# A graph network's first stage: when an array is cleared, and which queue carries the first tiles' rows

**Profiler page.** One profiled execution on the slowest core, in us unless ns is written; L12 is line 12 of the kernel. 1 busy time (PEld: TensorE's weight loads), 2 busy tenths in 40 slices (PEclk: granted clock), 3 DMA queues, 4 the chain that ended last, 5 costly groups with the idle time before them and its releaser, 6 DMA issues. The chain is left out here.

```text
span 2240.1 us, 51311 instructions
## 1 busy us (share of the span) xinstructions
PE 2033.8 (91%) x13516; PEld 1882.7 (84%) x13516; DVE 1533.3 (68%) x3255; ACT 1051.7 (47%) x2630; POOL 1512.0 (67%) x1586
## 2 busy tenths in 40 slices
PE   6699999999999999999798788987897888998997
PEld 6699999999999999999798577776776777877886
DVE  6689999999999999999575444454444444544444
ACT  2478878888888888888566011111111111111111
POOL 3477777777777777777000777777777777777774
PEclk9899999999999999999899565577556555556555
DMA  7855555555555555554232333333333233323332
GB/s 265 301 167 155 156 157 157 156 156 155 156 155 155 157 156 158 156 156 146 73 103 72 84 83 84 83 81 83 82 83 83 83 84 82 83 81 84 83 84 49
DMA packets 192351, 276.04 MB, mean 123 GB/s; under 512 B 43027, under 2 KB 148038, under 8 KB 190758
## 3 DMA queue, kind: packets, MB, share of 16 engines
q0 software_dynamic: 63232, 155.81, 24.1%
q1 hardware_dynamic: 128918, 119.42, 18.4%
q10 hardware_dynamic: 144, 0.13, 0.0%
HBM read 247.43 MB, written 27.75 MB: 123 GB/s over the span
## 5 line engine op out<-in xcount | busy, mean ns | idle before, releaser
L1414 POOL DMA_INDIRECT ga<-p_t,ia x784 | 745.5, 951 | 406.9 <-issue 212.7
L571 POOL DMA_INDIRECT ga<-a_t,ia x768 | 734.1, 956 | 234.0 <-issue 177.0
L1609 ACT COPY ga<-psum 128x512 f32<-128x512 f32 x196 | 114.7, 585 | 859.5 <-PE psum L1521 856.1
L769 PE MATMUL psum<-wm_hi,h_hi 128*128 128x256 f32 x1568 | 450.9, 288 | 0.5 <-DVE m_lo L974 0.5
L770 PE MATMUL psum<-wm_lo,h_hi 128*128 128x256 f32 x1568 | 434.1, 277 | 0.0
L771 PE MATMUL psum<-wm_hi,h_lo 128*128 128x256 f32 x1568 | 433.7, 277 | 0.0
L1658 DVE TENSOR_TENSOR_SCAN ga<-rel,ga,psum 128x512 f32<-128x512 bf16 x196 | 250.7, 1279 | 214.2 <-PE psum L1512 209.9
L1530 PEld LDWEIGHTS psum<-bias,ga 128*128 128x128 f32 x1568 | 331.7, 311 | 1.1 <-DVE bias L1666 0.7
L1530 PE MATMUL psum<-bias,ga 128*128 128x64 f32 x1568 | 330.0, 386 | 0.3 <-issue 0.3
L1512 PE MATMUL psum<-diag,ga 128*128 128x128 f32 x784 | 199.2, 402 | 140.1 <-DMA ga<-p_t,ia 140.1
L1512 PEld LDWEIGHTS psum<-diag,ga 128*128 128x128 f32 x784 | 127.4, 200 | 223.2 <-DMA ga<-p_t,ia 204.0
(11 more groups left out here) (176 smaller groups left out, 3191.2 us busy)
## 6 DMA issues: line engine op xcount, KB each, us to landing
rel<-rel_t SPq DMA_DIRECT2D x196, 128.0 KB
win<-bb_t SPq DMA_DIRECT2D x392, 64.0 KB
rel<-pen_t SPq DMA_DIRECT2D x196, 128.0 KB, 3.0
ga<-a_t,ia POOLq DMA_INDIRECT x784
ga<-p_t,ia POOLq DMA_INDIRECT x784
bb_t<-bb_s SPq DMA_DIRECT2D x12, 1024.0 KB, 7.2
a_t<-a_s SPq DMA_DIRECT2D x12, 512.0 KB, 3.8
xa<-in_x SPq DMA_DIRECT2D x50, 64.0 KB, 1.8
```

The source lines that it names most:

```text
L571: pool.indirect_dma_start(ga[:, s, j, :], None, a_t, bass.IndirectOffsetOnAxis(ap=ia[:, s, j:j + 1], axis=0)).then_inc(s_g[s], 16)
L769: pe.matmul(out, h1_hi[:, q, k, here], wm2_hi[:, k, :], start=(jj == 0 and k == 0), stop=False)
L1414: pool.indirect_dma_start(gp[:, s, j, :], None, p_t, bass.IndirectOffsetOnAxis(ap=ia[:, s, j:j + 1], axis=0)).then_inc(s_g[s], 16)
```

**Timings so far.**

| what | value |
|---|---|
| time, median of 3 | 2240.91 us |
| the profiled execution's own time | 2242.04 us |
| its span | 2240.1 us |
| PE busy | 2033.8 us (91%) |
| DVE busy | 1533.3 us (68%) |
| ACT busy | 1051.7 us (47%) |
| POOL busy | 1512.0 us (67%) |
| HBM traffic over the span | 123 GB/s |

**Computes.**

```python
row, col = (edge_index[0], edge_index[1])
msg_in = jnp.concatenate([node_features[row], node_features[col]], axis=-1)
h = jax.nn.relu(msg_in @ Wm1 + bm1)          # (100000, 256)
h = jax.nn.relu(h @ Wm2 + bm2)
messages = h @ Wm3 + bm3
agg = jax.ops.segment_sum(messages, col, num_segments=num_nodes)
agg = agg / jnp.clip(count, 1.0)[:, None]
node_in = jnp.concatenate([node_features, agg], axis=-1)
upd = jax.nn.relu(node_in @ Wn1 + bn1) @ Wn2 + bn2
x = layernorm(x + node_features + upd)
...
msgs = z[edge_dst] @ Wd + z[edge_src] @ Ws + edge_weight[:, None] * ww[None, :] + bm
agg = jax.ops.segment_max(msgs, edge_dst, num_segments=n)
...
```

**Modification.** The array of sums (agg) is cleared after the edge loads, in 17 pieces, and GpSimd goes to both only when wm1 is split. The ring of x has 4 buffers instead of 3 and lies in a part of the gather buffers; its loads are given out by SyncE for chunks 0 and 2 and by ScalarE for all others. ScalarE also gives out the store of rel_s, now after chunk 10, and the first tiles' rows, after its copies of B chunks 6 to 9. A's ring has 4 buffers instead of 3. The stores of the last 3 chunks of B are given out by SyncE at the start of the next stage's program. The change in `long` is in a branch that these inputs don't take.

```diff
+HELD = 3
+ZEROED = 17
...
-            RX, RA, RH = 3, 3, LAG + 2
+            RX, RA, RH = 4, 4, LAG + 2
...
-            xb = tmp("xb", [P, RX, Q, D])
+            xb = ga[:, BEGUN:U, :, :].rearrange("p s j f -> p (s j f)").rearrange("p (r c f) -> p r c f", r=RX, c=Q)
...
+            def store_b(eng, g):
+                eng.wait_ge(s_bl, g + 1)
+                eng.dma_start(chunk(bb_t, g), bb_s[:, g % RB, 0:size(g), :, :].rearrange("p c a f -> p c (a f)").bitcast(F32)).then_inc(s_bst[g % RB], 16)
...
             def _(pool):
...
-                pool.memset(agg[:, :], 0.0)
+                pool.wait_ge(s_wm1_hl, 2)
                 for out, in_ in (
...
                     pool.dma_start(out, in_).then_inc(s_edges, 16)
+                for part in range(ZEROED):
+                    pool.memset(agg[:, part * (NB + 1) * W2 // ZEROED:(part + 1) * (NB + 1) * W2 // ZEROED], 0.0)
...
             def _(sp):
+                sp.dma_start(xb[:, 0, 0:size(0), :], chunk(d["x"], 0)).then_inc(s_x[0], 16)
                 sp.dma_start(wm1[:, :].rearrange("p (a n) -> p a n", a=2),
                              d["L0_gnn_Wm1"].rearrange("(a p) n -> p a n", p=P)).then_inc(s_wm1, 16)
-                for g in range(RX):
-                    sp.dma_start(xb[:, g, 0:size(g), :], chunk(d["x"], g)).then_inc(s_x[g], 16)
+                sp.dma_start(xb[:, 2, 0:size(2), :], chunk(d["x"], 2)).then_inc(s_x[2], 16)
                 for g in range(NG):
-                    nxt = g + RX
-                    if nxt < NG:
-                        sp.wait_ge(s_xt_ps, g + 1)
-                        sp.dma_start(xb[:, nxt % RX, 0:size(nxt), :], chunk(d["x"], nxt)).then_inc(s_x[nxt % RX], 16)
                     sp.wait_ge(s_a, g + 1)
                     sp.dma_start(chunk(a_t, g), a_s[:, g % RA, 0:size(g), :]).then_inc(s_ast[g % RA], 16)
                     if g >= LAG:
-                        store_b(g - LAG)
-                    if g == NG - 2:
-                        sp.wait_ge(s_rel, 2)
-                        sp.dma_start(rel_t..., rel_s[:, :, :]).then_inc(s_mask_st, 16)
-                for g in range(NG - LAG, NG):
-                    store_b(g)
-                    if g == NG - LAG + 1:
-                        sp.wait_ge(s_mask_st, 16); sp.wait_ge(s_near, 1); (s_bst[0], s_bst[1])
-                    if NG - LAG < g <= NG - LAG + U:
-                        (the rel row and the two windows of tile g - NG + LAG - 1)
+                        store_b(sp, g - LAG)
+                for g in range(NG - LAG, NG - HELD):
+                    store_b(sp, g)
...
             def _(act):
                 def high(g):
                     act.wait_ge(s_xt_ps, g + 1)
+                    nxt = g + RX
+                    if nxt < NG:
+                        act.dma_start(xb[:, nxt % RX, 0:size(nxt), :], chunk(d["x"], nxt)).then_inc(s_x[nxt % RX], 16)
...
+                def first_rows(s):
+                    base = act.value_load(near_i[0:1, s:s + 1], min_val=0, max_val=2 * Q * P - WIN)
+                    act.dma_start(rel[:, s, :], rel_t[T * s:T * s + T].partition_broadcast(P)).then_inc(s_mask[s], 16)
+                    for part in range(2):
+                        act.dma_start(win[WIN * part:WIN * part + WIN, s, :].bitcast(F32),
+                                      bb_t[bass.ds(base, WIN), H * part:H * part + H]).then_inc(s_win[s], 16)
+                act.dma_start(xb[:, 1, 0:size(1), :], chunk(d["x"], 1)).then_inc(s_x[1], 16)
                 act.dma_start(bm1[:, :], d["L0_gnn_bm1"].partition_broadcast(P)).then_inc(s_bm1, 16)
+                act.dma_start(xb[:, 3, 0:size(3), :], chunk(d["x"], 3)).then_inc(s_x[3], 16)
...
+                    if g == LAG + 3:
+                        act.wait_ge(s_rel, 2)
+                        act.dma_start(rel_t..., rel_s[:, :, :]).then_inc(s_mask_st, 16)
                 for g in range(NG - LAG, NG):
                     b_high(g)
+                    if g == NG - LAG:
+                        act.wait_ge(s_mask_st, 16); act.wait_ge(s_near, 1); (s_bst[0], s_bst[1])
+                    if g < NG - LAG + U:
+                        first_rows(g - NG + LAG)
...
     (next stage, SyncE)
+                for g in range(NG - HELD, NG):
+                    store_b(sp, g)
                 either(sp, short, long)
```

More of the change, by code:

```diff
@@ L246, in _ @@
             def _(sp):
-                def store_b(g):
-                    sp.wait_ge(s_bl, g + 1)
-                    sp.dma_start(chunk(bb_t, g), bb_s[:, g % RB, 0:size(g), :, :].rearrange("p c a f -> p c (a f)").bitcast(F32)).then_inc(s_bst[g % RB], 16)
+                sp.dma_start(xb[:, 0, 0:size(0), :], chunk(d["x"], 0)).then_inc(s_x[0], 16)
                 sp.dma_start(wm1[:, :].rearrange("p (a n) -> p a n", a=2),
                              d["L0_gnn_Wm1"].rearrange("(a p) n -> p a n", p=P)).then_inc(s_wm1, 16)
-                for g in range(RX):
-                    sp.dma_start(xb[:, g, 0:size(g), :], chunk(d["x"], g)).then_inc(s_x[g], 16)
+                sp.dma_start(xb[:, 2, 0:size(2), :], chunk(d["x"], 2)).then_inc(s_x[2], 16)
                 for g in range(NG):
-                    nxt = g + RX
-                    if nxt < NG:
-                        sp.wait_ge(s_xt_ps, g + 1)
-                        sp.dma_start(xb[:, nxt % RX, 0:size(nxt), :], chunk(d["x"], nxt)).then_inc(s_x[nxt % RX], 16)
                     sp.wait_ge(s_a, g + 1)
@@ L262, in _ @@
                     if g >= LAG:
-                        store_b(g - LAG)
-                    if g == NG - 2:
-                        sp.wait_ge(s_rel, 2)
-                        sp.dma_start(rel_t.rearrange("(p a c) -> p a c", a=2, c=T), rel_s[:, :, :]).then_inc(s_mask_st, 16)
-                for g in range(NG - LAG, NG):
-                    store_b(g)
-                    if g == NG - LAG + 1:
[L270 to L273, removed]
-                    if NG - LAG < g <= NG - LAG + U:
[L275 to L280, removed]
+                        store_b(sp, g - LAG)
+                for g in range(NG - LAG, NG - HELD):
+                    store_b(sp, g)
             @block.tensor
@@ L346, in _ @@
                         high(g + 2)
+                    if g == LAG + 3:
+                        act.wait_ge(s_rel, 2)
+                        act.dma_start(rel_t.rearrange("(p a c) -> p a c", a=2, c=T), rel_s[:, :, :]).then_inc(s_mask_st, 16)
                 for g in range(NG - LAG, NG):
                     b_high(g)
+                    if g == NG - LAG:
+                        act.wait_ge(s_mask_st, 16)
+                        act.wait_ge(s_near, 1)
+                        for r in range(2):
+                            act.wait_ge(s_bst[r], 16)
+                    if g < NG - LAG + U:
+                        first_rows(g - NG + LAG)
                     if g == NG - LAG:
@@ L665, in long @@
                     later_weights()
+                    for s in range(U):
+                        sp.wait_ge(s_win[s], 32)
                     sp.wait_ge(s_same, 1)
```

**Effect.** Change in run time: -0.52%.

The changed kernel takes 2228.86 us (median of 5 runs, 2226.76 to 2230.1) against 2240.91 us for the kernel before: 12.05 us less, a ratio of 0.9948 with a 95% interval of 0.9933 to 0.9963. Its profiled execution took 2228.84 us, its span is 2226.9 us against 2240.1.

What follows compares the result with a forecast made beforehand. The first stage was taken to be held by wm1's late split and its tail, with DMA engines full: 85.4 - 6.4 - 6 = 73 us. Less 3 us for late gathers, net gain 9.4 us: 2231.5 us, range 2226 to 2237.

Steps and rivals of the forecast that it cites:

- its three terms: First stage: 6.4 us from an earlier split of wm1, 6 us from its tail, less 3 us for late gathers.
- The split of wm1: First stage's start: wm1's cast took 6.78 us beside GpSimd's clearing; clearing after the split gives back about 6.4 us.
- the tail: First stage's end: rows in ScalarE's queue let stores leave about 5 us earlier, last three not waited for; 6 us.
- The price: After the first stage: held B chunks run beside the gathers of tiles 2 and 3; 3 us taken back.
- The strongest way to the other side: First stage bound by DMA bytes, first gathers 7 us late, ScalarE in its DMA issues; split's gain lost, 2242 us.

**Why the prediction was right in its total, and in which steps it was not.**

The forecast was 2231.5 us (9.4 us less), and the kernel took 2228.86 us (12.05 us less). The direction, the place and the range held. Of its three terms the first had the right mechanism and too large a size, the second did not come about as described, and the third came near in size; a fourth, the loads of x, was missing. That the sum came out near was in part luck.

**The main cause.** The first stage ends 12.8 us earlier (72.62 against 85.40 us). 9.5 us of that come from its start and middle, which no longer wait for the clearing of the sums array and for the loads of x: with only these two changes the stage ended at 75.92 us and the kernel took 2233.64 us against 2243.61 us on the same chip, a ratio of 0.9958, where the whole change has 0.9948. The other 3.3 us come at the stage's end, where the next stage no longer waits for SyncE to give out rows and stores.

**The split of wm1, said to give 6.4 us.** The mechanism is right. VectorE's cast of 128x512 took 6.78 us, from 6.63 to 13.41 us, while GpSimd's clearing ran from 2.07 to 13.12 us, and 0.43 us in each of the six kernels where nothing was cleared beside it, 6.93 and 7.08 us in the two others that kept the early clearing. The Trainium skill, page "SBUF — State Buffer", section "Who interferes with whom", says that VectorE in a two-port mode and GpSimd share a pair of ports as an exclusive lock, and the later one waits for the whole instruction; the trace agrees, as the slow cast ended 0.29 us after the clearing. The size was too large: with the clearing moved alone the split ended 6.3 us earlier, but the stage only 4.4 us earlier (81.01 us, ratio 0.9974), and TensorE then stood for x, 2.43 us and 1.73 us at two of its chunks. Where x was no longer in the way the clearing gave more: 5.3 us of the stage's end when it alone was put back into the changed kernel, and 5.4 us when it was added to the new loads of x (81.30 to 75.92 us).

**The loads of x, not in the sum at all.** This is the step of the prediction that failed most. The kernel before had TensorE waiting for loads of x six times, 5.3 us in total, between 14 and 100 us; the prediction spoke only of the clearing and the tail. A ring of 4 instead of 3, chunk 0 ahead of wm1 and the loads in ScalarE's queue, with nothing else changed, ended the stage 4.1 us earlier (81.30 us, ratio 0.9968). The queue is the small part of that: with the loads of x given back to SyncE, the ring of 4 and all else of the change kept, the stage ended only 1.0 us later. The ring and chunk 0's place weren't run apart.

**The tail, said to give 6 us: stores of B earlier by 5 us with the rows in ScalarE's queue, and the last three not waited for.** It gave 3.3 us, and not in that way. With only the first tiles' rows (rel and the windows of B) put back in SyncE's queue, the copies of B came earlier, not later (chunk 10 at 58.92 against 64.85 us), and the stage ended at 71.44 us, 1.2 us ahead of the changed kernel. The windows' issues take ScalarE 2.54, 2.72, 2.13 and 1.60 us for the four tiles, at DMA shares of 1.01 to 1.03, and stand ahead of its copies of B. The stores didn't leave earlier for it, since each waits for the copies of its chunk: ScalarE's last copy of B, which starts when a store has landed, started at 68.05 us, against 66.39 us with the rows in SyncE's queue. Its wait was shorter, 2.32 against 4.01 us, only because ScalarE came to it later. The Trainium skill, page "DMA: Bandwidth & Descriptors", section "Issuing engines are not separate DMA queues", says that transfers from any engine's queue run on the same 16 DMA engines and only the issue time is saved. The runs agree: between 45 and 60 us the DMA share was 0.99 with the rows in ScalarE's queue and 1.00 with them in SyncE's, and what changed was which engine stood in the issue.

With all 13 stores of B given out in the first stage, none held for the next, the stage ended at 72.87 us, 0.25 us later. Neither part is thus worth anything by itself once the other is there; with both taken away (and A's fourth buffer with them) it ended at 75.92 us. The reason is the last program to finish. With the rows and all stores in its program SyncE gave out until 73.44 us, 3.8 us after VectorE was done; with either of them gone SyncE was done at 69.7 to 70.7 us, about with VectorE (68.5 to 71.1 us).

**The price, said to be 3 us of late gathers.** In the two executions in the profiles it was 2.5 us: of 12.8 us at the end of the first stage 10.3 us were left at the end of the second. TensorE waited 2.28 us for the rows of tile 2, but it had also waited for gathered rows in the kernel before, twice, 1.0 us together. So late gathers are 1.3 us of it. Another 0.9 us is the clock behind the wait: the eight products of tile 2 took 1.97 us at a granted clock of 0.50, and 1.09 us at 1.00 before. With no store held that wait was gone, another of 1.83 us came later, and the second stage lost 1.2 us instead of 2.5; so far as one execution of each can show, the held stores are part of the price. The length of the second stage differs by up to 5.5 us between the nine kernels' executions, so a value near 3 us is no proof of the size.

**The strongest way to the other side** was a first stage bound by DMA bytes, so that the early start only fills the queue sooner, with gathers 7 us late and ScalarE standing in its own issues ahead of the copies of B. One part of it came true, ScalarE in its issues; it cost 1.2 us of the stage's end. The other parts did not: the DMA engines did fill (a share of 1.01 from 15 us on instead of 0.86), but before the change they had not been full in the first 45 us, at 101, 293 and 286 GB/s in the three stretches of 15 us, against 423 GB/s in the fourth. That left room for the earlier start, and TensorE waited 2.28 us for the gathers of tile 2, not 7.

**How 9.4 us came near 12.05.** 6.4 and 6 were forecast; the end of the stage moved by 4.4 (clearing) + 4.1 (x) + 1.0 (the two together) + 3.3 (the end parts) = 12.8 us, against the forecast 12.4. A missing term of 4.1 us made up for two that were too large by 2.0 and 2.7 us; with the 1.0 us of the two together that is 0.4 us more than forecast. The price was 2.5 instead of 3 us. That leaves 10.3 us; the median's 12.05 us has an interval of 8.3 to 15.0 us by the ratio's, and holds it.

**What to carry to other kernels.**

A long memory operation on GpSimd belongs behind the short casts that others wait for: look not for its length but for what VectorE operation beside it is many times longer than its twin elsewhere. When one delay at the start of a stage is taken away, sum also the waits behind it that the trace already shows, since they are what the early start meets next. At a stage's end, list for every engine when its program is done: a change there is worth the gap between the last and the next to last, so two ways of relieving the same queue are not worth twice, and giving the issues to an engine with computing to do may cost more than it saves.

**What the runs showed of the hardware.**

- The time an engine spends in giving out the same two window loads varies by a factor of over three. In the first stage, at DMA shares of 0.91 and more, it was 1.60 to 3.85 us for the pair over all nine kernels, in either queue (2.54, 2.72, 2.13 and 1.60 us in ScalarE's of the changed kernel, where it delays the copies behind it); the one pair given out there at a lower share, 0.61, took 1.14 us. The share alone doesn't set it: in the second stage of the changed kernel one pair took 2.36 us at a share of 0.96 and the next 1.14 us at 0.97. What does is open.
- An earlier start isn't kept whole by the stage behind it: the second stage, from its first VectorE operation to the degree copy, took 995.3 us in the kernel before, 995.8 to 998.7 us in seven kernels with other starts, and 1000.8 us in one, with waits of TensorE for gathered rows of up to 2.72 us in the tiles of its first 40 us.
- In the last 20 us of the program the granted clock of TensorE differs between executions of the same code: 0.50 from 2215 to 2235 us in the kernel before, and 0.58 from 2204 to 2214 us, then 0.77 from 2214 to 2224 us in the changed kernel. TensorE had been busy for 7.46 us of the first 10 us of this in the one and for 7.39 us in the other. The way from the last gather to the end is 24.9 to 25.3 us long in six of nine executions and 22.4 to 22.8 us in three.
